# Graph network kernel: layer one block by block while edges are filed, one-hots of destinations stored from that pass, and a step that does its own block before it prepares the next

### What is the reference?

```
x = _layernorm(x + _L0_gnn_ref(x, ...))      # 3 rounds: agg = segment_sum(x[src], dst); two small products
x = _layernorm(x + _L1_gnn_ref(x, ...))      # an MLP on each edge (x[src], edge_attr), mean by destination
x = _layernorm(x + _L2_gnn_ref(x, ...))      # attention over edges, softmax by destination
x = _layernorm(x + _L3_gnn_ref(x, ...))      # a product for each of 3 relations, summed by destination
```

```
for i in range(3):
    agg = jax.ops.segment_sum(x[src], dst, num_segments=N_NODES)
    h = (1.0 + eps[i]) * x + agg
    h = relu(_bn(h @ W1[i] + b1[i])); h = relu(_bn(h @ W2[i] + b2[i])); x = _bn(h)   # relu too if i < 2
```

### What does the change do?

The separate pass over the records is taken out with its buffers (`dst_rec`, `dst_twice`, `hot_ahead`). SP's loop over blocks starts at block 0 and, for each block, stores the block's MLP part, then `hot_d` from the block's own preparation (`sp_hot`), then the rest, and only then waits for the records of block `d + 2` (before, up to three blocks ahead). DVE's `dve_hots` waits in addition for the store of `hot_out` two blocks back. On DVE the ids of block `d + 1` move behind the casts of block `d`; on ACT the packing of block `d + 1` moves from the start of the step to its end; on PE the last nine matmuls of `pe_z` move ahead of the turning of block `d + 1`.

```
@@ sp_shadow
             sp_block_in(sp, 0)
             sp_block_in(sp, 1)
-            sp_hot_ahead(sp)
             ahead = 0
-            for d in range(1, NT):
+            for d in range(NT):
                 if d < NT - 1:
                     sp_e1(sp, d, 0)
-                sp_block_in(sp, d + 3)
+                sp_hot(sp, d)
+                sp_block_out(sp, d)
+                if d >= 1:
+                    sp_segments(sp, d - 1)
                 while ahead < NA and AHEAD_FROM + 2 * ahead <= d:
-                    if ahead == 0:
-                        for half in range(2):
-                            sp.wait_ge(sem(f"hot_stored{half}"), 16 * (NT // 2 + 1 - half))
                     sp.wait_ge(sem(f"adj_stored{ahead % 2}"), 16 * ((d - 1 - ahead % 2) // 2 + 1))
                     sp_adjacency(sp, ahead)
                     ahead += 1
-                sp_block_out(sp, d)
-                sp_segments(sp, d - 1)
+                sp_block_in(sp, d + 2)
...
-        def sp_hot_ahead(sp):
...
-        def dve_hot_ahead(dve, chain):
...
+        def sp_hot(sp, d):
+
+            sp.wait_ge(sem("hot"), 3 * d + 3)
+            sp.dma_start(hot_out[d], hot_d[d % 2].rearrange("p j n -> p (j n)"))\
+                .then_inc(sem(f"hot_stored{d % 2}"), 16)
@@ dve_shadow
                 if 2 <= step <= NT + 1:
                     dve_z(dve, chain, 0, step - 2)
-                if step + 1 < NT:
-                    dve_ids(dve, chain, step + 1)
...
                 if step + 1 < NT:
+                    dve_ids(dve, chain, step + 1)
                     dve_hots(dve, chain, step + 1)
-                if step == 0:
-                    dve_hot_ahead(dve, chain)
@@ dve_hots
                 dve.wait_ge(sem("adj_mm"), 7 * (d - 1))
+                dve.wait_ge(sem(f"hot_stored{d % 2}"), 16 * (d // 2))
@@ pe_shadow
                     pe_adjacency(pe, d, 6)
+                if 1 <= d <= NT:
+                    pe_z(pe, 0, d - 1, range(Z_CUTS[1], NT))
                 if d + 1 < NT:
                     wait_cast(pe, d, 5)
                     pe_turn(pe, d + 1, 0)
-                if 1 <= d <= NT:
-                    pe_z(pe, 0, d - 1, range(Z_CUTS[1], NT))
@@ act_shadow
                 d = step
-                if d + 1 < NT:
-                    act_pack(act, d + 1)
...
                 if d + 1 < NT:
+                    act_pack(act, d + 1)
                     act_turned(act, d + 1)
```

More of the change, by code:

```diff
@@ L274, in build @@
         adj_end = ring.at
[L275 to L279, removed]
         e1_at = Carver(arena, rec_at)
@@ L2182, in pool_records @@
                         in_=rec_in[:, t, :], in_offset=None).then_inc(sem(f"filed{c % 2}"), 16)
-        BLOCK0_OUT = 18
         AHEAD_FROM = 7
```

### Where does the old version spend its time?

The page is one execution under the profiler, slowest core; times in us unless marked ns, Lnnn a source line. Parts: engine busy times, 40 slices in busy tenths (PEclk is TensorE's granted clock), DMA queues, the critical chain, the costliest instruction groups (busy, mean ns, idle before and its releaser), DMA issues.

```text
span 1874.2 us, 47563 instructions
## 1 busy us (share of the span) xinstructions
PE 1253.6 (67%) x19829; PEld 1147.1 (61%) x19830; DVE 1048.1 (56%) x2392; ACT 735.4 (39%) x2012; POOL 575.2 (31%) x683
## 2 busy tenths in 40 slices
PE   6730000000000888899989999996999998999896
PEld 2620000000000677678979999996999997999896
DVE  7320000410101888854475555556888888988886
ACT  5120000000100888842134444334666665655553
POOL 1677777877776000000014444430000000000000
PEclk7555555555555999999989999997999999899998
DMA  6700001932423999966648888756666652344442
GB/s 220 286 25 15 15 15 57 320 99 71 145 71 113 357 373 392 363 268 224 255 186 303 306 306 305 300 221 220 240 234 241 230 189 74 130 175 160 164 170 93
DMA packets 89727, 371.63 MB, mean 198 GB/s; under 512 B 24140, under 2 KB 35681, under 8 KB 82529
## 3 DMA queue, kind: packets, MB, share of 16 engines
q1 hardware_dynamic: 76194, 360.82, 52.8%
q0 software_dynamic: 13312, 7.69, 1.7%
HBM read 262.76 MB, written 105.68 MB: 197 GB/s over the span
## 4 chain that ended last, share of the span: by engine, by line
PE 47%; POOL 22%; DVE 13%; issue 11%; ACT 5%; DMA 3%; DVEq 0%; POOLq 0%; SPq 0%; ACTq 0%
POOL recs L2180 22%; PE ps L3032 8%; PE ps L3653 8%; PE ps L2684 6%; PE ps L3020 6%; PE ps L3300 5%; PE ps L3667 3%; ACT arena L2603 2%; PE ps L2558 1%; DVE arena L3242 1%; DVE arena L2425 1%; DVE arena L3243 1%; ACT arena L3372 1%; PE ps L3356 1%; PE ps L2543 1%
## 5 line engine op out<-in xcount | busy, mean ns | idle before, releaser
L2180 POOL DMA_INDIRECT recs<-arena x416 | 421.1, 1012 | 167.9 <-issue 126.0
L2543 PE MATMUL ps<-arena 128*128 128x128 bf16 x625 | 62.9, 226 | 395.5 <-ACT arena L2592 386.6
L2543 PEld LDWEIGHTS ps<-arena 128*128 128x128 bf16 x625 | 40.2, 99 | 416.5 <-issue 397.2
L3090 POOL CAST arena<-arena 128x512 f32<-128x512 bf16 (+1 forms) x175 | 118.5, 679 | 539.6 <-DMA arena<-hot_out 371.4
L2284 DVE TENSOR_SCALAR arena<-arena 128x52 bf16<-128x52 int32 x25 | 5.1, 205 | 441.4 <-DMA arena<-recs 441.4
L3653 PE MATMUL ps<-arena 125*128 125x64 bf16 x5850 | 195.1, 195 | 13.7 <-issue 13.7
L3653 PEld LDWEIGHTS ps<-arena 125*128 125x128 bf16 x5850 | 189.6, 99 | 14.5 <-issue 14.3
L3699 ACT ACTIVATE arena<-ps,arena 128x64 f32<-128x64 f32 x650 | 141.6, 334 | 106.4 <-PE ps L3667 106.4
L3032 PE MATMUL ps<-arena 128*128 128x125 f32 x1300 | 182.2, 282 | 0.0
L3176 DVE TENSOR_TENSOR arena<-ps,arena 128x512 f32<-128x512 f32 (+1 forms) x175 | 114.1, 653 | 117.8 <-PE ps L3020 114.7
L3123 ACT ACTIVATE arena<-arena 128x512 f32<-128x512 f32 (+1 forms) x175 | 105.0, 601 | 171.1 <-DVE arena L3176 171.1
(11 more groups left out here) (387 smaller groups left out, 2504.7 us busy)
## 6 DMA issues: line engine op xcount, KB each, us to landing
arena<-ids_out SPq DMA_DIRECT2D x100, 832.0 KB, 6.4
arena<-hot_out SPq DMA_DIRECT2D x75, 832.0 KB, 6.3
arena<-e_out SPq DMA_DIRECT2D x25, 1664.0 KB, 6.8
arena<-adj_out SPq DMA_DIRECT2D x41, 800.0 KB, 7.4
e_out<-arena SPq DMA_DIRECT2D x25, 1024.0 KB, 5.4
arena<-recs SPq DMA_DIRECT2D x50, 468.0 KB, 5.7
hot_out<-arena SPq DMA_DIRECT2D x25, 832.0 KB, 5.6
adj_out<-arena SPq DMA_DIRECT2D x25, 800.0 KB, 7.0
```

The lines of the kernel that those rows point to most:

```text
L2180: nc.gpsimd.indirect_dma_start(out=recs, out_offset=bass.IndirectOffsetOnAxis(ap=slot_row[:, t:t + 1], axis=0), in_=rec_in[:, t, :], in_of ...
L2543: ins = M(to, hot_s[d % 2][:, j, :], hot_d[d % 2][:, j, :], start=True, stop=j != d, skip_group_check=True)
L3090: nc.gpsimd.tensor_copy(hot_e[s % NH][:, 0:len(js), :], hot_in[d % 2][:, js[0]:js[0] + len(js), :])\
```

### How long did it take before?

| what | value |
|---|---|
| median of 3 runs | 1877.14 us (1873.39 to 1882.41) |
| the profiled execution's own time | 1876.01 us |
| its span, first to last instruction | 1874.2 us |
| PE busy | 1253.6 us, 67% of the span |
| DVE busy | 1048.1 us, 56% |
| ACT busy | 735.4 us, 39% |
| POOL busy | 575.2 us, 31% |
| mean granted TensorE clock | 0.824 of full speed |

### What was expected?

It took POOL's filing and the 24 steps after it, which did not overlap, to bound the kernel. Terms -200 - 20 + 17 + 1 + 1 + 1 + 3 = -197 took 1876.0 to 1679 us; 80% range 1662 to 1724.

### Did it help?

The kernel now needs 11.0% less time.

The changed kernel took **1669.36 us** in the median (4 runs, 1669.12 to 1676.31), the kernel before 1876.93 (4 runs, 1873.39 to 1882.41): ratio 0.8901, 95% interval 0.8869 to 0.8932. The forecast was 1679, its range 1662 to 1724. The profiled execution took 1669.21 us with a span of 1667.4, that is 206.8 less than the profiled one before.

What follows compares the result with a forecast made beforehand.

Steps and rivals of the forecast that it cites:

- the likeliest case: Whole kernel: the forecast itself, 1679 us, own range 1664 to 1694, chance 0.72.
- The steps move under filing: Blocks' steps: work starts when a block's own records are filed, only the last block stays behind filing; -200 us.
- The pass: POOL's filing: removing the separate pass over the records ends the stalls its DVE instructions cause; -20 us.
- what takes its place: POOL's filing: one-hot instructions of blocks 2 to 23 now stall it, +17 us; DVE's other step work, +1.
- the first rival: POOL's filing: stalls grow with all DVE work, +52 us or more, 1710 to 1749 us; chance 0.13.
- DMA, 0: POOL's filing: busy DMA engines do not slow it; cost 0.
- the one rival on the slower side: Filing's small writes queue behind stores on shared DMA engines, POOL waits, slower than before; 1928 us at 2.0 a filing; chance 0.02.
- SP's order: SP's queue: block d + 2's load stands last and later stores queue behind its wait; cost 0, at worst few us; +1.
- The steps keep up: Steps under filing: ACT's chain takes 13 to 18 us, against blocks arriving every 21.9, at the end 17.1; +1 us.
- The order inside a step: DVE, ACT, PE: moving ids behind casts avoids a one-block lag of 17 to 34 us at the end; no term.
- The clock: PE behind filing: block 24's step and the last product may run at lower clock, 8 us at worst; +3.

Runs made afterwards that it cites:

- the loads held back: Changed kernel, but every block from block 2 on is loaded only when the last chunk is filed: 1914.39 us, ratio 1.0208.
- the second profile: Changed kernel run and profiled once more, unchanged, beside later experiments: 1669.9 us, ratio 0.8882.
- the long kernel: Changed kernel with two one-hot instructions a block of 1.89 us each in place of six: 1695.62 us, ratio 0.9037.
- the short kernel: Changed kernel with twelve one-hot instructions a block, each half the size, in place of six: 1675.66 us, ratio 0.8933.
- the old order: Changed kernel with the order inside a step on DVE, ACT and PE as in the kernel before, SP as changed: 1671.85 us, ratio 0.8913.

### Why was the prediction right, and by what it missed?

The mechanism, its sign and its place were right: the last filing still sets the end, one block stands behind it, and the likeliest case came in. The time is 9.6 us below the forecast, and no single term is behind it: about half arises up to the end of block 24's one-hots, and 4.3 us in stages that nobody changed. Against the profiled execution the sum said -197 and -206.8 was measured; the terms are these.

*The steps move under filing, -200.* Shown. From the last filing's start to the end of block 24's one-hots I had 609.7 - 598.2 = 11.5 us; measured 604.77 - 594.24 = 10.5. Delaying the loads takes all of it back, and 38 us more.

*The pass, -20, and what takes its place, +17 and +1.* 20.0 and 16.0 measured (14 in the second profile), so filing ended 4.0 us earlier for the 2 forecast. The reading that the earlier trace rows carry the price, and not the length of DVE's work as the first rival had it, is what the long and short kernels bear out: the length of a single instruction sets the price. The +52 and more of that rival would have needed instructions like the pass's; the long kernel has just those for its one-hots, and it costs 26 us.

*DMA, 0.* The share went from 6% to 57% in the window of 150 to 300 us, POOL waited for a chunk only 3 times in the whole filing, 0.9 us together, and the gaps stayed at 0.30. With the loads held back the median filing is the same 958 ns. That was the one rival on the slower side, and nothing of it appeared.

*SP's order, +1.* There was no loss: from issue to DVE's start the load of block 24 took 599.76 - 596.43 = 3.3 us, where the pass's had taken 4.0. The stores that I was afraid of are issued behind it.

*The steps keep up, +1.* They do, with room: DVE waits 277.7 us for records over the 25 blocks. The mean clock was 0.71 from 150 to 300 us, where I had priced the step at 0.5, so the 13 to 18 us of the ACT chain were an upper bound that wasn't reached. What the prediction left out is the store of one-hots, which the changed step has and the 8.7 us of the step before do not. The changed step, run by itself, takes 11.9 us (10.7 to 11.0 with the DMA engines full, the rest from the late load). The omission cost the forecast nothing, as 11.9 lies under the 17.1 us in which blocks arrive and under the 13 to 18 that I had allowed; it did break my expectation for the kernel with the loads held back, 1844 us where 1914 was measured.

*The order inside a step.* The prediction called the lag that it avoids "17 to 34 us at the end"; the old order costs 3.9 us there and some 2 in the median. This step of the prediction failed. It entered the sum at no price, so the time doesn't show it; used as the price of the reorder alone it would have been wrong by a factor of four or more.

*The clock, +3.* From the one-hots' end to round one's last product the shift shrinks from 205.1 to 202.5: +2.6. The windows of 605 to 615 us at 0.50 and 0.66 are that. The eight matmuls just ahead of block 24's adjacency, for example, took 1.94 us in the changed kernel (606.19, above) and 1.08 in the kernel before, where the clock was up:

```profile
811.33 1.08 PE L2756 MATMUL ps<-wgin,xt_rows 64*125 64x64 f32 x8 [0.18 <-DVE xt_rows L2826]
```

*What is left.* In shifts against before: 205.1 at the one-hots of block 24, where the terms up to there come to 200.2, so 4.9 us of the miss are in place by then; 202.5 at round one's last product; 206.8 at the end. The last 4.3 us arise behind it, in code that nobody changed. From round one's last product to the end it was 1055.9 us before and 1051.6 after, and 1053.6 in the second profile of the changed kernel, whose median (1669.9) is that of the first measurement. So the time is a steady one, and some 2 of the 4.3 us are spread. The relation stage has more than all of it; its first group on PE and its last long one before, and then after, are:

```profile
1600.44 0.77 PE L3653 MATMUL ps<-arena 125*128 125x64 bf16 x11
...
1858.91 1.31 PE L3667 MATMUL ps<-arena 128*125 128x192 bf16 x12
```

```profile
1401.20 1.03 PE L3611 MATMUL ps<-arena 125*128 125x64 bf16 x16
...
1654.23 1.64 PE L3625 MATMUL ps<-arena 128*125 128x192 bf16 x16
```

From start to start that is 258.5 us and 253.0. The same stage took 256.4 in the second profile of the changed kernel, 256.2 with the old order, 253.1 in the short kernel: it differs by 3.4 us among executions of the same code. Of the kernel before there is one profile, so whether the 2 us from 256.4 to 258.5 are more of this spread or something that the change brings can't be told; both are open.

### What carries over to other kernels?

Where one engine's long job and everybody else's work don't overlap, the price of moving the work under the job is what it does to that job and the single block left behind it, not the length of its steps: step orders that by themselves, behind filing, take 10.7 to 16.3 us gave times within 3 us of each other under it, as each is shorter than the 17 us between arrivals. A lag of one block in a pipeline costs, behind the last arrival, the work that is left, and not another interval of arrival. And when GpSimd issues indirect transfers beside VectorE, cut VectorE's long instructions: pieces of 0.55 to 0.87 us did here what could be had, and shorter ones gave nothing more.

### What did the runs show of the hardware?

- The mean granted clock from 150 to 300 us was 0.71 with PE 46% busy, where it had been 0.50 with PE idle. From 605 to 610 us it was 0.50, where PE worked again after having waited for the last block (3.45 us ahead of 606.19).
- A filing of 0.958 us was held to 2.49 us by a tensor_tensor of 1.89 us, to 1.30 among ones of 0.34 to 0.54. In the long kernel all 48 held filings began inside such an instruction, and the 9 that overlapped one but had begun before it were not held. Cutting 1.89 us into pieces of 0.55 to 0.87 took two thirds of the stall away, cutting to 0.34 to 0.54 nothing more.
- Another form does it too. A tensor_scalar in f32 held a filing by 0.4 us in the changed kernel, though the filing had begun some 0.01 us ahead of it; it ends 0.83 us behind the tensor_scalar. POOL and then DVE:

```profile
350.08 1.36 POOL L2175 DMA_INDIRECT recs<-arena  x1 [0.30 <-issue]
...
350.09 0.52 DVE L2782 TENSOR_SCALAR xt_rows<-tabn,fold,prm 64x500 f32<-64x500 f32 x1
```

- DMA engines busy with stores and loads from SP's queue did not lengthen the median filing: it is 958 ns in every kernel, with a share of 0.57 from 150 to 300 us in the changed one and 0.06 in the one before. At 0.99 (330 to 360 us before), 11 of the 19 filings that began there took under 0.975 us, and the other 8 had begun inside a one-hot instruction of the pass.
